# Masked queries made a group ahead, the V projections apart, a second output bank, and the first group's output projection by halves, in a fused attention and experts kernel

### What is the reference?

```python
x = x + einsum(einsum(x, A[lang]), B[lang]) + emb[lang]
# attention: query from s, keys and values from x (masked by length), plus one self key
q = (s + b_self) @ Wq + bq;  k = (cat([x + b_prev, s + b_self]) @ Wk + bk);  v = cat([x, s]) @ Wv + bv
score = cat([mask(q @ k_x.T * SCALE), (q * k_s).sum(-1) * SCALE]);  w = softmax(score)
x = x + (w[:-1] @ v_x + w[-1] * v_s) @ Wo + bo
# layer 2: two shared experts and one chosen expert, 128 -> 512 -> 128 with relu
gate = softmax(relu(cat([eo[:, 0], s0[:, 0], s1[:, 0]]) @ g1) @ g2)
x = x + eo * gate[0] + s0 * gate[1] + s1 * gate[2]
# layer 3: three shared experts and two chosen experts with fixed weights, gated alike
x = x + (a * wa + b * wb) * g[0] + s0 * g[1] + s1 * g[2] + s2 * g[3]
```

### What does the change do?

- The four masked copies of q (`q_heads`) of the next group are made at units 28 to 29.5 (29.5 to 31 in SECOND), behind the projections, instead of at units 1.5 to 7 of the next walk (6.5 to 9.5 in SECOND).
- The two V projections become a step, `proj_v`; q's projection comes ahead of them. For group 1 they lie in SECOND's gate at unit 11 and write `bank_v`.
- In SECOND's gate S(2) comes behind the logit, M(4) behind `mix2`, M(5) at 12.5; S(3), M(6), M(7), the transposes and the masks of the maximum come later by a unit or two. In STEADY S(2) and M(4) go ahead of layer 3's logit and M(5) behind it, and the gate of layer 2 lies between E(2)'s two halves.
- The output of layer 3's units 5 (not for the first group) and 7 goes to `bank_v` instead of `bank_o`, but for the last group.
- In START Wo and its residual are done in two halves; f1 of units 0 and 1 stands between them. The fixed weights' table (`weights`, its second part `weights_sum`) and `split_w` 0 and 1 go ahead of the second pair's maximum.

```diff
 
-def among_units(steps_at):
+def among_units(steps_at, started=0):
 
 
     steps = []
     for u in range(UNITS):
-        steps.append(f("f1", u))
+        if u >= started:
+            steps.append(f("f1", u))
         steps += steps_at.get(u - 0.25, [])
         if u == L3_FIRST - 1:
...
@@ -115,44 +116,50 @@
 
 
 START = [a("load"), a("consts"), a("load_s"), a("lora1"), a("stage"), a("natural"), a("split_s"),
-         a("lora2"), a("split_x"), a("biases"), a("proj"), a("self"), p("load"), *heads(a, "first_q"),
+         a("lora2"), a("split_x"), a("biases"), a("proj"), a("proj_v", 0), a("proj_v", 1), a("self"), p("load"),
+         *heads(a, "first_q"),
          *[a("half", k) for k in range(4)], a("M", 0), a("half", 4), a("M", 1), a("half", 5), a("high_w", 0), a("high_w", 1),
          a("M", 2), a("M", 3), a("pair_exp", 0), a("pair_t", 0), a("half", 7), a("M", 4), a("pair_max", 0), a("half", 6),
          a("M", 5), *[a("pair_heads", jj) for jj in range(J)], a("E", 0), a("X", 0), a("M", 7), a("X", 1), a("M", 6),
-         a("pair_exp", 1), a("E", 1), a("pair_t", 1), a("pair_max", 1), a("self_sub"), a("X", 2), a("X", 3),
-         *[a("pair_heads", J + jj) for jj in range(J)], a("AV", 0), a("E", 2), a("self_w"), a("X", 4), a("weights"),
-         a("split_w", 0), a("split_w", 1), a("AV", 1), a("fin", 0), a("rec", 0), a("rec", 1), a("X", 5),
+         a("split_w", 0), a("split_w", 1), a("pair_exp", 1), a("weights"), a("E", 1), a("pair_t", 1), a("pair_max", 1),
+         a("weights_sum"), a("self_sub"), a("X", 2), a("X", 3),
+         *[a("pair_heads", J + jj) for jj in range(J)], a("AV", 0), a("E", 2), a("self_w"), a("X", 4),
+         a("AV", 1), a("fin", 0), a("rec", 0), a("rec", 1), a("X", 5),
          a("E", 3), a("AV", 2), a("X", 6), a("X", 7), a("att", 0), a("AV", 3), a("fin", 1),
-         a("rec", 2), a("rec", 3), a("att", 1), p("load_s"), a("wo"), p("lora1")]
+         a("first_wo", 0), a("f1", 0), a("f1", 1), a("rec", 2), a("rec", 3), a("att", 1), p("load_s"), a("first_wo", 1),
+         p("lora1")]
 
 SECOND = among_units(join(
-    {0: [f("split2")], 0.5: [a("lora2"), a("split_s")], 1: [a("split_x")], 2: [a("proj"), p("load")],
-     2.5: [f("high_w", 2)], 4: [a("self")], 4.5: [f("split_w", 2)], 5: [a("S", 0), a("M", 0)], 5.5: [a("M", 1)], 6.5: [a("q_heads", 0), a("q_heads", 1)],
+    {0: [f("split2")], 1.5: [a("lora2"), a("split_s")], 2: [a("split_x")], 2.5: [a("proj"), p("load")],
+     3.5: [f("high_w", 2)], 4: [a("self")], 4.5: [f("split_w", 2)], 5: [a("S", 0), a("M", 0)], 5.5: [a("M", 1)], 6.5: [a("q_heads", 0), a("q_heads", 1)],
      7: [f("high_w", 3)], 7.5: [f("split_w", 3)], 8: [a("S", 1), a("M", 2)], 8.5: [a("M", 3)], 9.5: [a("q_heads", 2), a("q_heads", 3)],
-     10.75: [a("S", 2)], 11: [f("hid", 0), f("logit", 0), a("M", 4), f("soft", 0), a("M", 5), f("mix2"), a("S", 3)],
-     12: [a("M", 6)], 12.5: [a("M", 7)], 13.5: [a("mexp")], 12.75: [f("high_w", 4)], 14: [f("split3"), f("split_w", 4)], 14.5: [a("mt")], 15: heads(a, "m_heads"),
-     15.5: [a("self_sub")], 16.5: [a("self_w")], 17: [a("E", 0), a("X", 0)], 17.5: [a("X", 1)],
+     11: [f("hid", 0), a("proj_v", 0), f("logit", 0), a("S", 2), f("soft", 0), a("proj_v", 1), f("mix2"), a("M", 4)],
+     12.5: [a("M", 5)], 12.75: [f("high_w", 4)], 14: [a("S", 3), f("split3"), a("M", 6), f("split_w", 4)], 14.5: [a("M", 7)],
+     15: [a("mexp")], 15.5: [a("mt")], 16: [*heads(a, "m_heads"), a("self_sub")],
+     16.75: [a("self_w")], 17: [a("E", 0), a("X", 0)], 17.5: [a("X", 1)],
      18.5: [a("E", 1), a("X", 2)], 19: [a("AV", 0), a("X", 3)],
      20.5: [a("E", 2), a("X", 4)], 21: [a("AV", 1), a("X", 5)], 21.5: [a("fin", 0), a("E", 3), a("X", 6)],
      22: [a("rec", 0), a("rec", 1), a("X", 7)], 22.5: [a("AV", 2)], 23: [a("att", 0)], 23.5: [a("AV", 3), a("fin", 1)],
      24.5: [a("rec", 2), a("rec", 3)], 25: [a("att", 1), p("load_s"), p("lora1")], 26: [a("wo")],
-     27.5: [p("lora2"), p("split_s")], 28: [p("split_x")], 28.5: [p("proj")], 30: [p("self")],
-     31.5: [p("S", 0), p("M", 0)]}))
+     27.5: [p("lora2"), p("split_s")], 28: [p("split_x")], 28.5: [p("proj"), p("proj_v", 0), p("proj_v", 1)],
+     29.5: [p("q_heads", 0)], 30: [p("self"), p("q_heads", 1)], 30.5: [p("q_heads", 2)], 31: [p("q_heads", 3)],
+     31.5: [p("S", 0), p("M", 0)]}), started=2)
 
 STEADY = among_units(join(
-    {0: [f("split2"), a("M", 1)], 0.5: [a("S", 1), a("M", 2)], 1: [a("M", 3)], 1.5: [l("hid", 1), a("q_heads", 0)],
-     2: [a("S", 2), l("logit", 1), a("M", 4), l("soft", 1)], 2.5: [a("M", 5), a("q_heads", 1)],
+    {0: [f("split2"), a("M", 1)], 0.5: [a("S", 1), a("M", 2)], 1: [a("M", 3)], 1.5: [l("hid", 1), a("S", 2), a("M", 4)],
+     2: [l("logit", 1), a("M", 5), l("soft", 1)],
      3.5: [a("S", 3), a("M", 6), l("mix3", 0)], 4.5: [a("M", 7), l("mix3", 1)], 5.5: [a("mexp"), l("mix3", 2)],
-     6.5: [a("mt"), l("mix3", 3)], 7: [a("q_heads", 2), a("q_heads", 3), a("m_heads", 0), a("m_heads", 1)],
+     6.5: [a("mt"), l("mix3", 3)], 7: [a("m_heads", 0), a("m_heads", 1)],
      7.5: [a("m_heads", 2), a("m_heads", 3), a("self_sub")],
      9: [a("E", 0), a("X", 0), a("X", 1)], 9.5: [a("self_w")],
      10.5: [a("E", 1), a("X", 2)], 10.75: [a("X", 3)],
-     11: [a("E", 2), f("hid", 0), a("X", 4), f("logit", 0), a("X", 5), f("soft", 0), a("AV", 0), f("mix2"),
+     11: [a("E_keys", 2), f("hid", 0), a("E_max", 2), a("X", 4), f("logit", 0), a("X", 5), f("soft", 0), a("AV", 0), f("mix2"),
           a("E", 3), a("X", 6), a("AV", 1)],
      12: [p("load"), a("X", 7), a("fin", 0)], 13: [f("split3")], 14: [a("AV", 2)], 14.5: [a("rec", 0), a("rec", 1)],
      15.5: [a("AV", 3), a("att", 0)], 16.5: [a("fin", 1)], 17: [a("rec", 2)], 17.5: [a("rec", 3)],
      18.5: [a("att", 1), p("load_s"), p("lora1")], 19.5: [a("wo")], 
-     21.5: [p("lora2")], 22: [p("split_s")], 22.5: [p("split_x")], 24.5: [p("proj")], 27: [p("self")],
+     21.5: [p("lora2")], 22: [p("split_s")], 22.5: [p("split_x")], 24.5: [p("proj"), p("proj_v", 0), p("proj_v", 1)],
+     27: [p("self")], 28: [p("q_heads", 0)], 28.5: [p("q_heads", 1)], 29: [p("q_heads", 2)], 29.5: [p("q_heads", 3)],
      30: [p("S", 0), p("M", 0)]}))
 
 LAST = among_units(join(
...
+        def residuals(i):
+
+            return i + (i > 0)
+
+        def value_bank(i, keys_too):
+
+            if i == 1:
+                return bank_v
+            return bank_a[3 if keys_too else 1]
+
+        def out_bank(j, o):
+
+            spare = j < groups - 1 and (o == 7 or (o == 5 and j > 0))
+            return bank_v if spare else bank_o
+
         def per_key(ap, parts=P):
...
@@ -640,15 +662,22 @@
                 wait(pe, dve_x1_lo, i + 1)
                 lo_pass(bank_a[3][:], w_hi[:, 1], flat(x1_lo)).then_inc(pe_proj, 1)
                 wait(pe, act_s2, i + 1)
-                wait(pe, dve_x2, i)
+                wait(pe, dve_x2, residuals(i))
                 wait(pe, dve_s2_lo, i + 1)
-                for bank, w in ((0, 1), (1, 2), (2, 0)):
+                for bank, w in ((0, 1), (2, 0)):
                     hi_passes(bank_a[bank][:], w_hi[:, w], w_lo[:, w], flat(s2_hi))
                     lo_pass(bank_a[bank][:], w_hi[:, w], flat(s2_lo)).then_inc(pe_proj, 1)
-                wait(pe, act_proj, 5 * i + 3)
+
+            def proj_v(i, keys_too):
+
+                bank = value_bank(i, keys_too)
+                if not keys_too:
+                    hi_passes(bank, w_hi[:, 2], w_lo[:, 2], flat(s2_hi))
+                    lo_pass(bank, w_hi[:, 2], flat(s2_lo)).then_inc(pe_proj, 1)
+                    return
+                wait(pe, act_proj, 5 * i + (4 if i == 1 else 1))
                 for b in range(NB):
-                    last = nc.tensor.matmul(bank_a[1][:, b * P:b * P + P], x1[:, b], wraw[:, 2],
-                                            start=True, stop=True)
+                    last = nc.tensor.matmul(bank[:, b * P:b * P + P], x1[:, b], wraw[:, 2], start=True, stop=True)
                 last.then_inc(pe_proj, 1)
 
             def self_(i, _):
...
                 else:
...
                 last.then_inc(pe_mt if c else pe_pair, 1)
 
             def E(i, b):
+                E_keys(i, b)
+                E_max(i, b)
+
+            def E_keys(i, b):
                 if b == 0 and i == 0:
                     pe.wait_ge(act_first_q, J)
                     pe.wait_ge(dve_max, 6)
@@ -714,6 +747,8 @@
                 for g in range(G):
                     rows = slice(J * DH * g, J * DH * (g + 1))
                     nc.tensor.matmul(bank_a[g], keys[rows, b], q_heads[rows, :, b, :], start=True, stop=False)
+
+            def E_max(i, b):
                 if b == 0 and i == 0:
                     pe.wait_ge(act_m_heads, J)
                 elif b == 0 or (b == 2 and i == 0):
...
+            def first_wo(i, pair):
+                pe.wait_ge(pool_att, pair + 1)
+                pe.wait_ge(act_exp, 8)
```

(74 more changed lines are left out.)

### What does the profiler show before the change?

One profiled execution on the slowest core, in us unless ns is written; L12 is line 12 of the kernel. 1 busy time (PEld: TensorE's weight loads), 2 busy tenths in 40 slices (PEclk: granted clock), 3 DMA queues, 4 the chain that ended last, 5 costly groups with the idle time before them and its releaser, 6 DMA issues.

```text
span 686.9 us, 12378 instructions
## 1 busy us (share of the span) xinstructions
PE 639.9 (93%) x4618; PEld 471.9 (69%) x4618; DVE 411.0 (60%) x832; ACT 337.1 (49%) x542; POOL 134.1 (20%) x197
## 2 busy tenths in 40 slices
PE   4865979999999999999999999999999999999997
PEld 3333748567687766876687675877677675979795
DVE  4756771777476575567576575666666574642425
ACT  2552617543745456362744447363654537444443
POOL 1111101014300160012400260011600152005000
PEclk9877989999999999999999999999999999999999
DMA  7004405103143040702225030611326030423100
GB/s 263 0 19 162 159 0 185 62 16 115 41 144 118 10 144 18 230 14 83 72 97 166 1 125 30 205 57 37 118 64 198 1 124 16 158 89 124 54 25 15
DMA packets 20002, 61.15 MB, mean 89 GB/s; under 512 B 3236, under 2 KB 3688, under 8 KB 19944
## 3 DMA queue, kind: packets, MB, share of 16 engines
q1 hardware_dynamic: 19224, 60.05, 27.1%
q10 hardware_dynamic: 720, 0.32, 0.2%
HBM read 58.26 MB, written 2.10 MB: 88 GB/s over the span
## 4 chain that ended last, share of the span: by engine, by line
PE 83%; DVE 12%; issue 2%; ACT 2%; DMA 1%; POOL 0%; ACTq 0%; DVEq 0%
PE banks L601 13%; PE banks L782 13%; PE banks L806 11%; PE banks L606 11%; PE banks L602 11%; PE banks L716 5%; PE banks L667 4%; PE banks L740 4%; DVE m_nat L1179 3%; PE banks L828 2%; DVE q_heads L1170 2%; PE banks L747 1%; PE banks L723 1%; PE banks L650 1%; PE banks L656 1%
## 5 line engine op out<-in xcount | busy, mean ns | idle before, releaser
L1232 DVE SCALAR_TENSOR_TENSOR h_lo<-banks,h_hi 128x512 fp32r<-128x512 f32 x160 | 110.4, 690 | 137.2 <-ACT h_hi L989 136.3
L989 ACT ACTIVATE h_hi<-banks 128x512 fp32r<-128x512 f32 x160 | 95.4, 596 | 116.3 <-PE banks L606 112.4
L782 PEld LDWEIGHTS banks<-x,ring 128*128 128x128 f32 x768 | 94.6, 194 | 16.2 <-issue 7.0
L782 PE MATMUL banks<-x,ring 128*128 128x128 f32 x768 | 105.0, 282 | 0.8 <-DVE x L1320 0.8
L806 PE MATMUL banks<-h_ex,ring 128*128 128x128 f32 x768 | 103.8, 278 | 0.0
L806 PEld LDWEIGHTS banks<-h_ex,ring 128*128 128x128 f32 x768 | 95.1, 193 | 4.7 <-ACT h_ex L986 1.9
L1179 DVE TENSOR_REDUCE m_nat<-banks 128x8 f32<-128x1024 f32 x64 | 76.6, 1216 | 12.8 <-PE banks L667 9.0
L986 ACT ACTIVATE h_ex<-banks,wab_g 128x512 f32<-128x512 f32 x64 | 44.0, 688 | 80.2 <-PE banks L782 80.1
L931 ACT ACTIVATE probs<-banks 128x1024 f32<-128x1024 f32 x64 | 63.8, 1024 | 29.4 <-PE banks L723 29.3
L601 PE MATMUL banks<-x_hi,sh_hi 128*128 128x512 f32 (+1 forms) x168 | 74.3, 442 | 0.0
L601 PE MATMUL banks<-h_hi,sh_hi 128*128 128x512 f32 x160 | 71.5, 447 | 0.1
(11 more groups left out here) (170 smaller groups left out, 909.2 us busy)
## 6 DMA issues: line engine op xcount, KB each, us to landing
ring<-experts SPq DMA_DIRECT2D x96, 512.0 KB, 4.1
x<-xT SPq DMA_DIRECT2D x8, 256.0 KB, 2.9
s<-sT SPq DMA_DIRECT2D x8, 256.0 KB, 4.1
out<-x SPq DMA_DIRECT2D x7, 256.0 KB, 2.1
ring<-shared SPq DMA_DIRECT2D x3, 512.0 KB, 5.9
outs<-shared SPq DMA_DIRECT2D x2, 512.0 KB, 7.9
const<-consts ACTq DMA_DIRECT2D x1, 257.5 KB, 3.7
wraw<-wqkvo SPq DMA_DIRECT2D x1, 256.0 KB
```

Of the source, the lines that this page charges most:

```text
L782: last = nc.tensor.matmul(bank[:, cc * P:cc * P + P], ring[:, n % RING, cc * P:cc * P + P], src, start=True, stop=True)
L989: nc.scalar.activation(dst, bank_h[u % 2], ACT.Relu).then_inc(act_unit, 1)
L1232: nc.vector.scalar_tensor_tensor(h_lo[:, u % 2], bank_h[u % 2], 0.0, h_hi[:, u % 2].bitcast(F32), ALU.max, ALU.subtract).then_inc(dve_lo, 1)
```

### How long did it take before?

| | before |
|---|---|
| median of 3 runs | 689.05 us (688.49 to 689.94) |
| the profiled execution | 688.71 us, span 686.9 us |
| PE busy | 639.9 us, 93% |
| DVE busy | 411.0 us, 60% |
| ACT busy | 337.1 us, 49% |
| POOL busy | 134.1 us, 20% |
| chain that ended last | PE 83%, DVE 12%, issue 2%, ACT 2% |
| mean granted TensorE clock | 0.975 of full speed |
| PE busy by stretch | 8.60 us of 40 to 60, 5.61 us of 90 to 100, 39.71 us of 340 to 380 |
| PE clock by stretch | 0.76 in 40 to 60, 0.84 in 90 to 100, 0.82 in 100 to 110, 1.00 in 120 to 620 |

### Did it help?

Run time went down by 2.5%.

The changed kernel takes 671.8 us (median of 4, 671.21 to 673.02) against 689.5 us: a ratio of 0.975, 95% interval 0.9738 to 0.9762, so 17.7 us off. In a second set of five executions it took 673.17 us (670.93 to 673.98) against 689.13 us, ratio 0.9768 (0.9754 to 0.9783). The profiled execution of the first set took 673.02 us, its span is 671.0 us; that of the second has a span of 668.9 us.

The account below looks back on a forecast made before the run. TensorE was taken to bound the kernel, with gains left in two holes and small waits. First Wo 5 us, second walk's gate 3 us and six steady walks 5 us sum to 13 us, so 676 us, range 669 to 684.

Parts of the forecast that it names:

- The steady walks: Six later Wo-to-Wo walks: waits for the maximum and masked q go; 0.8 us a walk, 5 us together.
- The charge: Steady walks: VectorE's four masks among shared units, whose split results TensorE needs, counted against the gain; no separate size given.
- The second output bank: Steady walks: a second bank for outputs hides a little of a copy; no separate size given.
- The maximum's wait of 0.6 us: Steady walks: TensorE's wait for the maximum, 0.6 us, should go.
- The first Wo: Start, before the first output projection, where TensorE idles 9.25 us: together 5 us to be won.
- the table and the splits: Before the first Wo: this VectorE work moves into earlier idle time; 1.8 us counted, as AV also holds the pair back.
- The two expert units done ahead and Wo by halves: At the first Wo: units filling the wait worth 2 to 3.8 us, halves about 0.7 us of Wo's 2.08 us.
- The gate of the second walk: Second walk, between softmax and mix, where TensorE waits 3.35 us: maxima leave the chain, V's projections fill it; together 3 us.
- The mix: Second walk's gate: with both maxima gone from VectorE's chain, it comes about 1.8 us earlier.
- The V projections: Second walk's gate: moved into the hole, they free about 1.6 us elsewhere.
- the later maxima: Second walk: they may come late for E, so the gate's gain was held to 3 us together.
- The strongest way to the other side: Every walk: masks of q and later maxima delay h_lo and E by over 2 us, about 692 us; slower given 0.05.

### Why was the prediction right, and which of its terms were off?

The forecast was 676 us, range 669 to 684, with 13 us from three sources. The kernel took 671.8 us, 17.7 us less than before. The way and the sources were right; the sizes were not, and one reason was wrong. That the sum came within 5 us is in part luck: one part of it was too small, and in another a term that was too small stood beside one that was too large.

**Where the 17.7 us are.** A walk here is the time from one group's output projection (Wo) to the next; E is the matmuls that make the scores again with the maximum taken off. In the six walks of the steady part and the end: by the traces 0.9 us in the first walk, 7.1 us in the five others and 0.8 us in the last stretch, together 8.8 us. In the first group's attention up to its output projection: 3.8 us in one profile, 5.9 us in the other, which had the higher clock there (0.91 against 0.79 of full speed from 20 to 60 us). In the second walk: 3.4 us. The main cause is VectorE work taken out of the way of two chains. The first is that of E in the steady walks: with the masks of q put back alone, a walk went from 77.38 to 78.23 us, 5.0 us over the six walks, TensorE waited 0.9 us for them, and the kernel took 678.09 us. The second is that of the first output projection: with the table of the experts' fixed weights and the splits of the shared weights put back alone, this projection's stretch was 3.2 and 5.3 us longer than in the two profiles, and the kernel took 678.46 us. The changed kernel itself took 671.8 and 673.17 us in its two sets. In the profiles with either part put back, a further 1.6 us lie in one walk that ran under a lowered clock, and the changed kernel's two profiles have none such.

**The steady walks, forecast 0.8 us each, were 1.4 us.** The step that failed is a mis-sized term. The prediction read it from two waits of TensorE's matmuls, 0.6 us each, one for the maximum and one for the masked q, less a charge because VectorE now makes the masks while TensorE needs its splits of the shared experts' hidden units. Three things were off:
- The charge did not arise. In 80 us of the steady part before, VectorE waited 14.0 us for ScalarE's relu ahead of its splits of the hidden units, and four masks took it 4.0 us; and TensorE's wait for the split hidden units stayed at 1.3 us of weight loads in a walk, before and after.
- The second output bank was counted as "a little". With all outputs back in one bank, and nothing else changed, a walk took 77.92 us, 0.54 us more, and the stretch from the last Wo to the end 86.28 us instead of 85.46. The list of matmul waits did not show it, as the wait sits in the weight loads: 1.8 us before, 1.1 us after, 2.0 us with one bank. So the bank is worth some 3.5 us of the 8.8 (five walks and the last stretch).
- The maximum's wait of 0.6 us did go, but brought almost nothing: with the old order of S, the maxima and the gates put back alone a walk was 0.14 us longer, since in the changed kernel TensorE waits 0.7 us for the exponential instead, a step later.

**The first Wo, forecast 5 us, was 3.8 to 5.9 us in its own stretch, for another reason than forecast.** The first group's four sequences go in two pairs, and VectorE ends each pair's attention with a division. The prediction gave the table and the splits 1.8 us, because AV, the matmuls that apply the probabilities to the values, was thought to hold the first pair back as well. That was misread: in the timeline before, the AV that pair needs is the one at 43.05 us, done at 44.1, while the division began at 49.52:

```profile
43.05 1.08 PE L740 MATMUL banks<-probs,vpad 128*32 128x128 f32 x32
```

All of the VectorE work from 44.32 to 49.6 us stood on the chain. With the table and the splits put back, the second pair's division began 14.17 us after that pair's maximum instead of 10.1 to 10.3 us; with only the 2.36 us of splits put back, 11.69 us. So 3.9 to 4.1 us reach the second pair. For the first pair it is 4.8 us, but in the changed kernel the second pair then waits for its own AV (0.6 to 0.8 us). The two expert units done ahead and Wo by halves, forecast at over 3 us, brought some 1 us, 0.1 us up to the first Wo and 0.9 us in the second walk: with both undone the second group's Wo started at 129.31 us instead of 128.27, and the kernel took 672.72 us. They fill 5.33 us of idle time, but the second half of Wo still waits for the attention, and of the two units' 1.8 us TensorE spends 0.8 us on new waits behind them (9.17 of 10 us busy from 60 to 70 us, against 10.00 with Wo whole). Where the clock is low they cost something too: in the first profile of the changed kernel their sixteen matmuls take 3.58 us, against 2.05 us in the second, and hold the second half of Wo back by 1.0 us after its input is ready. So the table and the splits were worth 3.2 to 5.3 us against 1.8, the units and the halves some 1 us against over 3; together, with the 0.9 us of the second walk, 4.7 to 6.8 us. That this is near the 5 us is luck. An idle stretch that is filled gives back only what the work behind it can then use.

**The gate of the second walk, forecast 3 us, was 1.3 to 2.5 us.** There the gate's softmax holds up the mix of the experts' outputs, and TensorE waits; the change takes two maxima out of that chain and puts the two V projections and one group of scores into the wait. Putting it back alone cost 1.3 us in its trace. Against the kernel before, the changed kernel with Wo whole, which differs from it in the second walk by this gate alone, is 2.5 us shorter from the LoRA matmul behind the first Wo to the second group's Wo (74.08 against 76.55 us). With the 0.9 us of the expert units done ahead, that makes up the second walk's 3.4 us. The two answers differ by 1.2 us, as the two parts share some time: without V's projections ahead of the gate TensorE waits 1.0 us for other engines there in the changed kernel, with them put back 0.3 us. The mix came earlier as forecast: the experts behind it start 4.57 us after the gate's first matmul instead of 6.82. The V projections lie in the hole as forecast. But the later maxima gave some back, 1.7 us of waiting for the exponential of the maxima (m_exp) and 0.4 us for their masks (m_heads); the prediction had named this and took too little for it.

**The strongest way to the other side**, masks that delay the hidden units' split in every walk, did not happen: TensorE's wait for that split stayed at 1.3 us in a walk.

**The clock.** The prediction counted nothing for a clock that rises. Before, TensorE had 0.84 and 0.82 of full speed from 90 to 110 us, around a stretch in which it had 5.61 us of work in 10; in the changed kernel, 1.00 there. With the gate of the second walk put back, 0.70 from 90 to 100 us, and sixteen matmuls that take 2.05 us at 1.00 took 3.78 us. These 1.7 us are more than the 1.3 us that putting the gate back cost, so no run separates the gain of the order from that of the clock. In the second profile of the changed kernel it was 1.00 from 50 to 140 us, in the first 0.83 from 50 to 60 us and 1.00 from there.

### What carries over to other kernels?

Look for work of another engine that sits in front of a chain's instruction in its queue and could run in that engine's own idle time: with the masks alone put back, 5 us of the 17.7 were lost, with the table and splits alone 3 to 5 us, while filling 5.3 us of TensorE's idle time gave some 1 us. Read the weight loads' waits as well as the matmuls', since a wait for a bank can stand there alone. And after taking one wait away, look which one comes next: the maximum's 0.6 us became 0.7 us at the exponential.

### What did the runs show of the hardware?

Single stretches of low clock come and go between executions. In the profile of the kernel with all outputs in one bank, one walk took 79.55 us where those behind it took 77.92 and 77.90, and a window by stretches of it reads (us, busy us of PE, PEld, DVE, ACT and POOL, granted clock, DMA share, GB/s):

```profile
252.00:256.00 4.00, 3.81 (x53) 2.36 (x52) 0.51 (x3) 2.06 (x3) 0.00 (x0) 1.00 0.00 0
256.00:260.00 4.00, 3.47 (x36) 1.84 (x40) 3.29 (x15) 1.60 (x3) 0.00 (x0) 0.59 0.00 0
260.00:264.00 4.00, 4.00 (x45) 3.65 (x38) 3.08 (x10) 2.35 (x4) 0.00 (x0) 0.98 0.03 6
```

0.59 is a mean over 4 us of which most is at the lower of the two levels, 1.2 GHz, the rest at 2.4 GHz. It stands right at the gate, where TensorE was busy for 3.81 of 4 us just ahead and 3.47 of 4 us within. Four other profiles have such a walk: 79.00 us against 77.39 with the gate of the second walk put back, 78.61 against 76.20 with the masks put back (0.8 of it theirs), 71.00 and 70.97 against 69.40 with the table and the splits, or the splits alone, put back. The same gate in the other walks of the same execution brought no drop. The Trainium skill, "TensorE: Matmul & The Clock Gate", Part 1, says that the array runs at half rate unless activity releases it; the drops stand at the gates' idle moments, which agrees, though most such moments brought none.

Each of these drops cost 1.6 us. Such drops may be why medians of variants whose walks differ by 0.1 us lay 2 to 3 us apart, so the walks here were read where none shows. The kernel before did not spread so: 688.25 to 690.19 us over all its executions. Why the changed one does (670.93 to 673.98 us) was not found; its two profiles show no such walk, and the 2.1 us between them lie ahead of the first LoRA matmul of the second group, at a granted clock of 0.79 and 0.91 from 20 to 60 us.
